# When ScalarE scales gathered rows, and how many semaphores announce them: a change to a fused transformer kernel

## The chip, the cores and the metric

The kernel runs on one core of a Trainium2 chip. The metric is device time in microseconds (us). Five engines of the core matter: TensorE (PE, matrix products; its weight loads are shown as PEld), VectorE (DVE), ScalarE (ACT), GpSimd (POOL, which here only issues gathers) and SyncE (SP, which issues plain transfers). Each engine works through its own instructions in order; semaphores tie them together.

## The reference, cut to what matters

The input is a signal x of shape (4, 64, 128, 64). It is turned into 4 sequences of 1024 tokens (16 patches for each of 64 variables). All widths are 64.

```python
h = tok(x, W)                                     # patches, real DFT, one linear map to 64
h = layernorm(h + attn(h, Wq, bq, Wk, bk, Wv, bv))  # causal, one head of 64
h = layernorm(h + ffn(h, ...))
# ffn: 8 heads; each token looks up keys and values in tables of 64*64 rows per head
q = (x @ Wq) * 64 ** -0.5                          # 8 heads of 64
scores, idx = topk(x @ Wq_pk against pk_keys, 16)  # two axes of 64 sub-keys, 16 best of each
final, ind = topk(all 256 sums of the two, 16)     # 16 table rows per token and head
w = softmax(final)
k = sum_k w * keys_table[ind];  v = sum_k w * values_table[ind]
out = causal_softmax(q k^T) v                      # over all tokens of the sequence
return out @ Wo
```

The weighted sum over 16 table rows per token and head is done in two ways. For heads 0 to 3 the 16 rows are gathered from memory, multiplied by their weights and added. For heads 4 to 7 the weights are spread over all 4096 table rows and multiplied with the table on TensorE (here called the dense product), with no gather.

## The kernel before

**Tiles.** The 4 sequences make 32 tiles of 128 tokens, 8 per sequence. Attention is causal, so a tile attends to `t % 8 + 1` blocks of 128 tokens: the first tile of a sequence is light and the eighth heavy. The pattern repeats four times.

**Steps.** Every engine's program is one loop over a step number `i` (from FIRST to LAST). A tile owns 32 steps (`SPAN`), and each piece of work has an offset in a table at the head of the file: tile t does it in step `32 * t + offset`. So all tiles overlap, and the order of the work on an engine is written out by hand. In this text "step 3" means every step with offset 3 modulo 32. Nothing but the semaphores holds two engines in the same step.

**The gathered heads.** POOL issues 16 indirect transfers per head (line 313), each bringing one table row of 128 floats (key and value side by side) to each of the 128 partitions. They go to the buffer `G`, which has room for two heads (`h % 2`). ACT multiplies each of the 16 parts by its weight (`scale_rows`, line 569, one instruction a row), DVE adds them up in `sum_rows` (lines 727 and 728, in steps 7, 14, 23 and 31 for heads 0 to 3), and this sum, `kv_summed`, lets POOL issue the head after next. `SCALE_AT` says in which steps ACT scales how many of the rows of each head; before the first row of a head it waits until all 16 transfers of the head have landed.

**The dense product.** PE expands scores into `psR` (lines 350 to 371), ACT takes two exponentials of 128x1024 in every fourth step (line 547, steps 0 modulo 4) and one Relu of 128x1024 in the steps that are 2 modulo 4 (`excess`, line 556, whose result PE adds back at line 371 two steps later), DVE selects (line 717), and PE multiplies with the table (line 409). When a head is done, ACT evicts the product from PSUM (`kvn[1]`, line 669) in steps 3, 11, 19 and 27.

**Attention.** For each of the nine score products of a tile: PE scores (line 328) in step s, DVE takes the row maximum (line 938), ACT takes the exponential with a row sum (`prob`, line 644) in step s+1, PE transposes it (line 333) and ACT copies the result to `pT` (line 579) in step s+2, PE multiplies with the values (line 339) in step s+3, and ACT scales the result into `on` (line 594) in step s+5. The score steps of the eight FFN heads are 10, 16, 20, 23, 27, 30, 2 and 6 (modulo 32), that of the first attention is 13. ACT also turns the summed keys into `kT` (line 624), the dense weights into `turned` (line 633; PE's part is line 446) and copies the router's scores `sims` (line 663, step 26).

In a step, ACT's order is: `on` and small copies, `kT`, `turned`, in even steps the scaling, `prob`, in odd steps the scaling, `big` (expand), then `pT` (ahead of or behind the exponentials or the Relu), `sims`, the eviction.

Of the kernel before, what the change touches and what calls it, by code (L numbers as in the profile page):

```python
# [32 lines left out]
GROUP = 4  # L33
# [27 lines left out]
EVICT_AT = [STEPS * (k + 1) - 1 + 2 * LAG for k in range(GROUP)]  # L61
SUM_AT = [7, 14, 23, 31]

SCALE_AT = [{3: 6, 5: 6, 6: 4}, {10: 4, 11: 6, 13: 6}, {19: 6, 21: 6, 22: 4}, {27: 6, 29: 6, 30: 4}]
TOKENS, PROJ, Y1, NORM1, X1T, SIMS, QUERIES, BACK, STORE, Y2, NORM2 = -61, -55, -46, -44, -41, -38, 7, 43, 47, 48, 52
KEYS0, PAIRS0, ROWS0 = (-37, -36, -35, -34), (-32, -31, -30, -29), (-23, -22, -21, -20)
KEYS1, PAIRS1 = (-28, -27, -26, -24), (-19, -18, -17, -16)
# [56 lines left out]
def build(nc, x, w_tok, w_qkv, w_pk, keys, w_q, table, dense, w_o, dft, ident_d, identb_d, nidentb_d, maskb_d, iota_d, hbase_d,  # L124
          sel_d, iota32_d, kconst_d, out):
    with ExitStack() as ctx:
# [6 lines left out]
        def sem(name):  # L133
            return ctx.enter_context(nc.semaphore(name))
# [104 lines left out]
        routed = sem("routed")  # L239
        split_ready = sem("split_ready")  # L240
        zr_ready = sem("zr_ready")
        gathered = [sem(f"gathered_{i}") for i in range(GROUP)]
        scaled = sem("scaled")
        kv_summed = sem("kv_summed")
        kv_evicted = sem("kv_evicted")
# [57 lines left out]
        @block.gpsimd  # L303
        def _(pool):
            for n in range(TILES * GROUP):
                t, h = divmod(n, GROUP)
                if h == 0:
                    pool.wait_ge(routed, t + 1)
                if n >= 2:
                    pool.wait_ge(kv_summed, n - 1)  # L310
                own(pool)
                for k in range(TOPK):
                    pool.indirect_dma_start(  # L313
                        G[:, h % 2, k, :], None, table, bass.IndirectOffsetOnAxis(idx[:, t % 2, h, k:k + 1], 0),
                    ).then_inc(gathered[h], 16)

        @block.tensor
        def _(pe):
# [214 lines left out]
        def _(act):  # L533
# [25 lines left out]
            def scale_rows(i):  # L559

                for h in range(GROUP):
                    done = 0
                    for at, rows in SCALE_AT[h].items():
                        t = tile_at(i, at)
                        if t is not None:
                            if done == 0:
                                act.wait_ge(gathered[h], 256 * (t + 1))
                            for k in range(done, done + rows):
                                last = nc.scalar.mul(G[:, h % 2, k, :], G[:, h % 2, k, :], wgt[:, t % 2, h, k:k + 1])  # L569
                            if done + rows == TOPK:  # L570
                                last.then_inc(scaled, 1)
                        done += rows
# [15 lines left out]
            for i in range(FIRST, LAST):  # L588
                item = ITEM.get(i - SCALED)
                if item and item[1] != OWN:  # L590
                    t, h = item
# [3 lines left out]
                t = tile_at(i, QUERIES + 1)  # L595
# [3 lines left out]
                t = tile_at(i, BACK + 1)  # L599
# [439 lines left out]
```

## Time and profile before

| what | value |
|---|---|
| time, median of 3 runs | 3044.49 us (3040.68 to 3048.09) |
| the profiled execution's own time | 3049.04 us |
| its span | 3047.2 us |
| PE busy | 2759.1 us (91%) |
| DVE busy | 2508.5 us (82%) |
| ACT busy | 2219.4 us (73%) |
| POOL busy | 2173.3 us (71%) |
| granted TensorE clock, mean | 0.966 |

A busy share is an average over stages. POOL's 71% needs care: it counts the gather instructions alone and leaves out the time between two of them in which the engine waits for nothing that the profile shows (called "issue"). The light and the heavy tiles of a sequence have to be read apart, and the rows below are taken from the second sequence: 897 to 1292 us are about its light tiles, 1292 to 1629 us its heavy ones and the start of the next sequence.

### The profile page before, as it was taken

How to read it: one execution, taken by the hardware profiler on the slowest of the kernel's cores; microseconds unless marked ns; L12 is line 12 of the kernel's file. 1: busy time of each engine (PE TensorE's matmuls, PEld its weight loads, DVE VectorE, ACT ScalarE, POOL GpSimd, SP SyncE). 2: the span in 40 equal slices, each digit the busy share in tenths (PEclk: the TensorE clock that was granted, in tenths of full speed). 3: DMA queues.
4: the chain of work that ended last, by engine and by line, in shares of the span. 5: the costliest groups of instructions: out<-in, count | busy, mean ns of one | idle time of the engine just before them, and what ended most of it. 6: DMA issues, size and time to landing. Idle time of an engine off the chain costs nothing.

```text
span 3047.2 us, 61767 instructions
## 1 busy us (share of the span) xinstructions
PE 2759.1 (91%) x19952; PEld 2001.2 (66%) x20208; DVE 2508.5 (82%) x9865; ACT 2219.4 (73%) x5187; POOL 2173.3 (71%) x2052
## 2 busy tenths in 40 slices
PE   3788999999998899999998889999999888999998
PEld 2456667776666666776766666776666666677666
DVE  5988888888788888888888888888888888888832
ACT  1567777777777777777777777778777777777774
POOL 0777777776677777777767777776667777777770
PEclk7799999999999999999999999999999999999998
DMA  4111211111111111111111111111111111111110
GB/s 161 52 56 56 58 52 52 54 55 50 47 51 57 56 56 56 56 49 52 52 50 56 57 50 55 55 58 53 54 43 52 57 57 55 57 49 47 46 50 9
DMA packets 77896, 166.56 MB, mean 55 GB/s; under 512 B 39421, under 2 KB 39870, under 8 KB 76990
## 3 DMA queue, kind: packets, MB, share of 16 engines
q0 software_dynamic: 65536, 134.35, 15.4%
q1 hardware_dynamic: 12038, 28.24, 2.8%
q8 instruction: 163, 2.67, 0.4%
q14 instruction: 159, 1.30, 0.1%
HBM read 161.40 MB, written 1.05 MB: 53 GB/s over the span
## 4 chain that ended last, share of the span: by engine, by line
PE 45%; POOL 20%; ACT 13%; issue 11%; DVE 9%; DMA 2%; DVEq 0%; ACTq 0%; SPq 0%
POOL G L313 20%; PE psW L409 13%; PE psS L328 8%; PE psM L339 7%; ACT G L569 4%; PE psR L350 4%; PE psR L356 3%; ACT ew L547 3%; PE psS L333 2%; ACT pT L579 2%; PE psR L371 2%; DMA G<-table,idx 1%; ACT prob L644 1%; DVE G L727 1%; DVE big L871 1%
## 5 line engine op out<-in xcount | busy, mean ns | idle before, releaser
L313 POOL DMA_INDIRECT G<-table,idx x2048 | 2173.1, 1061 | 805.5 <-issue 656.9
L409 PE MATMUL psW<-tab,ew 128*128 128x128 f32 x8192 | 1124.9, 285 | 51.1 <-ACT kvn L669 48.2
L409 PEld LDWEIGHTS psW<-tab,ew 128*128 128x128 f32 x8192 | 1022.9, 197 | 104.7 <-ACT kvn L669 58.3
L569 ACT ACTIVATE G<-G,wgt 128x128 f32<-128x128 f32 x2048 | 639.7, 392 | 129.6 <-DMA G<-table,idx 126.4
L547 ACT ACTIVATE ew<-psR 128x1024 f32<-128x1024 f32 x512 | 495.7, 1021 | 110.6 <-PE psR L357 108.4
L717 DVE SCALAR_TENSOR_TENSOR ew<-psR,ew 128x1024 f32<-128x1024 f32 x256 | 312.5, 1221 | 170.4 <-PE psR L357 158.1
L938 DVE TENSOR_REDUCE col<-psS 128x1 f32<-128x256 f32 (+7 forms) x288 | 216.6, 752 | 171.7 <-PE psS L329 169.0
L328 PE MATMUL psS<-kT,qT 64*128 64x512 f32 (+3 forms) x768 | 298.3, 495 | 53.8 <-ACT pT L579 52.2
L556 ACT ACTIVATE over<-psR,shift 128x1024 bf16<-128x1024 f32 x256 | 284.3, 1110 | 69.6 <-PE psR L357 69.0
L350 PE MATMUL psR<-turned,sel 64*128 64x512 bf16 x1024 | 316.8, 388 | 9.9 <-DVE ew L717 8.1
L351 PE MATMUL psR<-turned,sel 64*128 64x512 bf16 x1024 | 317.1, 388 | 0.0
L356 PE MATMUL psR<-turned,sel 64*128 64x512 bf16 x1024 | 315.8, 389 | 0.2
L357 PE MATMUL psR<-turned,sel 64*128 64x512 bf16 x1024 | 315.9, 389 | 0.0
L727 DVE TENSOR_TENSOR G<-G 128x1024 f32<-128x1024 f32 (+2 forms) x384 | 299.5, 780 | 10.9
L644 ACT ACTIVATE prob<-psS,col 128x256 f32<-128x256 f32 (+7 forms) x288 | 212.5, 738 | 122.0 <-DVE col L938 121.0
L339 PE MATMUL psM<-vs,pT 128*128 128x64 f32 x2304 | 292.9, 273 | 1.1 <-ACT pT L579 1.1
L339 PEld LDWEIGHTS psM<-vs,pT 128*128 128x128 f32 x2304 | 283.2, 195 | 3.4 <-ACT pT L579 1.5
L356 PEld LDWEIGHTS psR<-turned,sel 64*128 64x128 bf16 x1024 | 94.9, 93 | 254.1 <-PE psR L351 184.2
L594 ACT ACTIVATE on<-psM,col 128x64 f32<-128x64 f32 x256 | 80.0, 313 | 209.7 <-PE psM L339 208.9
L579 ACT COPY pT<-psS 128x256 f32<-128x256 f32 (+7 forms) x288 | 184.4, 640 | 61.6 <-PE psS L333 59.8
L333 PE MATMUL psS<-ident,prob 128*128 128x128 f32 x1296 | 204.7, 286 | 19.9 <-ACT prob L644 19.9
L328 PEld LDWEIGHTS psS<-kT,qT 64*128 64x128 f32 x768 | 131.7, 186 | 133.9 <-issue 128.1
(132 smaller groups left out, 3863.4 us busy)
## 6 DMA issues: line engine op xcount, KB each, us to landing
G<-table,idx POOLq DMA_INDIRECT x2048, 2.5
xin<-x SPq DMA_DIRECT2D x32, 512.0 KB
tab<-dense SPq DMA_DIRECT2D x4, 2048.0 KB, 15.5
out<-y SPq DMA_DIRECT2D x32, 32.0 KB
tab<-w_tok SPq DMA_DIRECT2D x1, 576.0 KB
iota<-iota_d SPq DMA_DIRECT2D x1, 256.0 KB
iota<-iota_d SPq DMA_DIRECT2D x1, 224.0 KB
kT<-w_pk SPq DMA_DIRECT2D x1, 128.0 KB, 7.0
```

What stands on the lines that cost most here:

```text
L313: pool.indirect_dma_start(G[:, h % 2, k, :], None, table, bass.IndirectOffsetOnAxis(idx[:, t % 2, h, k:k + 1], 0),).then_inc(gathered[h], 16)
L328: pe.matmul(dst[:, at * P:(at + width) * P], q, keys_[:, at * P:(at + width) * P], start=True, stop=not last)
L339: last = pe.matmul(psM[:, 0:D], pT[:, j * P:(j + 1) * P], values(j), start=(j == 0), stop=(j == n - 1))
L350: pe.matmul(bank[:, 0:512], sel[0:D, 2 * which, :], one, start=first, stop=False).then_inc(halves[which], 1)
L351: pe.matmul(bank[:, 512:1024], sel[D:P, 2 * which + 1, :], two, start=first, stop=False).then_inc(halves[which], 1)
L356: pe.matmul(bank[:, 0:512], sel[D:P, 2 * which, :], two, start=False, stop=True).then_inc(products[which], 1)
L357: pe.matmul(bank[:, 512:1024], sel[0:D, 2 * which + 1, :], one, start=False, stop=True).then_inc(products[which], 1)
L409: last = pe.matmul(psW[:, 0:KV], ew[beta // 2 % EW][:, beta % 2, q * P:(q + 1) * P], tab[k][:, c, :], start=(c == 0), stop=(c == CHUNKS - 1))
L547: nc.scalar.activation(ew[n % EW][:].rearrange("p s k -> p (s k)"), psR[n % RING][:], ACT.Exp).then_inc(e_ready, 1)
L569: last = nc.scalar.mul(G[:, h % 2, k, :], G[:, h % 2, k, :], wgt[:, t % 2, h, k:k + 1])
L717: nc.vector.scalar_tensor_tensor(out=weights, in0=psR[n % RING][:], scalar=15.5, in1=weights, op0=ALU.is_le, op1=ALU.mult).then_inc(w_read ...
L727: link(nc.vector.tensor_tensor(rows[:, 0:half], rows[:, 0:half], rows[:, half:2 * half], ALU.add))
```

## The change

There are two semaphores for each gathered head now instead of one. The first eight transfers of the head count up the first, the last eight the second (8 transfers x 16 = 128 per tile). ACT waits for the first before row 0 and for the second before row 8.

`SCALE_AT` is rewritten. Before, the 16 rows of a head were scaled in three groups, of 6, 6 and 4 rows (head 1: 4, 6, 6), in steps 3, 5, 6 / 10, 11, 13 / 19, 21, 22 / 27, 29, 30. Now they are scaled in four groups of 4 rows, in steps 1, 2, 5, 6 / 9, 10, 13 (8 rows) / 17, 18, 21, 22 / 25, 26, 29, 30. The sums on DVE keep their steps. The instructions on PE and DVE keep their order; POOL's keep theirs too, with another semaphore.

```diff
--- before.py
+++ after.py
@@ -61,7 +61,7 @@
 EVICT_AT = [STEPS * (k + 1) - 1 + 2 * LAG for k in range(GROUP)]
 SUM_AT = [7, 14, 23, 31]
 
-SCALE_AT = [{3: 6, 5: 6, 6: 4}, {10: 4, 11: 6, 13: 6}, {19: 6, 21: 6, 22: 4}, {27: 6, 29: 6, 30: 4}]
+SCALE_AT = [{1: 4, 2: 4, 5: 4, 6: 4}, {9: 4, 10: 4, 13: 8}, {17: 4, 18: 4, 21: 4, 22: 4}, {25: 4, 26: 4, 29: 4, 30: 4}]
 TOKENS, PROJ, Y1, NORM1, X1T, SIMS, QUERIES, BACK, STORE, Y2, NORM2 = -61, -55, -46, -44, -41, -38, 7, 43, 47, 48, 52
 KEYS0, PAIRS0, ROWS0 = (-37, -36, -35, -34), (-32, -31, -30, -29), (-23, -22, -21, -20)
 KEYS1, PAIRS1 = (-28, -27, -26, -24), (-19, -18, -17, -16)
@@ -239,7 +239,7 @@
         routed = sem("routed")
         split_ready = sem("split_ready")
         zr_ready = sem("zr_ready")
-        gathered = [sem(f"gathered_{i}") for i in range(GROUP)]
+        gathered = [[sem(f"gathered_{i}_{half}") for half in range(2)] for i in range(GROUP)]
         scaled = sem("scaled")
         kv_summed = sem("kv_summed")
         kv_evicted = sem("kv_evicted")
@@ -312,7 +312,7 @@
                 for k in range(TOPK):
                     pool.indirect_dma_start(
                         G[:, h % 2, k, :], None, table, bass.IndirectOffsetOnAxis(idx[:, t % 2, h, k:k + 1], 0),
-                    ).then_inc(gathered[h], 16)
+                    ).then_inc(gathered[h][k // 8], 16)
 
         @block.tensor
         def _(pe):
@@ -563,8 +563,8 @@
                     for at, rows in SCALE_AT[h].items():
                         t = tile_at(i, at)
                         if t is not None:
-                            if done == 0:
-                                act.wait_ge(gathered[h], 256 * (t + 1))
+                            if done % 8 == 0:
+                                act.wait_ge(gathered[h][done // 8], 128 * (t + 1))
                             for k in range(done, done + rows):
                                 last = nc.scalar.mul(G[:, h % 2, k, :], G[:, h % 2, k, :], wgt[:, t % 2, h, k:k + 1])
                             if done + rows == TOPK:
```

The first place is ACT in steps 17 to 20 of a tile with 7 blocks (width 896): `prob` of head 1, the Relu, `pT`, `kT`, the eviction `kvn`, `turned`, the exponentials. Before:

```order
 L644 ACTIVATE prob,col<-psS,col 128x896
 L556 ACTIVATE over<-psR,shift 128x1024
 L579 COPY pT<-psS 128x896
 L621 COPY vs<-kvn 128x64
 L624 COPY kT<-psM 64x128
 L569 ACTIVATE G<-G,wgt 128x128 x6
 L669 ACTIVATE kvn<-psW,zr 128x128
 L633 COPY turned<-psM 128x512
 L547 ACTIVATE ew<-psR 128x1024 x2
```

And after:

```order
 L644 ACTIVATE prob,col<-psS,col 128x896
 L569 ACTIVATE G<-G,wgt 128x128 x8
 L556 ACTIVATE over<-psR,shift 128x1024
 L579 COPY pT<-psS 128x896
 L621 COPY vs<-kvn 128x64
 L624 COPY kT<-psM 64x128
 L669 ACTIVATE kvn<-psW,zr 128x128
 L633 COPY turned<-psM 128x512
 L547 ACTIVATE ew<-psR 128x1024 x2
```

Six scaled rows have left the place behind `kT` and ahead of the eviction; eight (four of step 17, four of step 18) stand ahead of the Relu and `pT`.

The second place is ACT in steps 11 to 14 of the same tile, where before there are two groups of six rows of head 1:

```order
 L594 ACTIVATE on<-psM,col 128x64
 L644 ACTIVATE prob,col<-psS,col 128x896
 L569 ACTIVATE G<-G,wgt 128x128 x6
 L669 ACTIVATE kvn<-psW,zr 128x128
 L602 COPY oT<-psM 128x512
 L579 COPY pT<-psS 128x896
 L547 ACTIVATE ew<-psR 128x1024 x2
 L623 COPY vs<-kvn 128x64
 L624 COPY kT<-psM 64x128
 L569 ACTIVATE G<-G,wgt 128x128 x6
 L633 COPY turned<-psM 128x512
```

And after:

```order
 L594 ACTIVATE on<-psM,col 128x64
 L644 ACTIVATE prob,col<-psS,col 128x896
 L669 ACTIVATE kvn<-psW,zr 128x128
 L602 COPY oT<-psM 128x512
 L579 COPY pT<-psS 128x896
 L547 ACTIVATE ew<-psR 128x1024 x2
 L623 COPY vs<-kvn 128x64
 L624 COPY kT<-psM 64x128
 L569 ACTIVATE G<-G,wgt 128x128 x8
 L633 COPY turned<-psM 128x512
```

Nothing is scaled between `prob` of step 11 and the exponentials of step 12 any more; the group behind `kT` has grown to eight rows.

## Rows read from the trace of the kernel before

**Rows 1.** The page: shares of the chain by engine, and the group of gathers.

```profile
PE 45%; POOL 20%; ACT 13%; issue 11%; DVE 9%; DMA 2%; DVEq 0%; ACTq 0%; SPq 0%
...
L313 POOL DMA_INDIRECT G<-table,idx x2048 | 2173.1, 1061 | 805.5 <-issue 656.9
```

**Rows 2.** Busy time (and instructions) by stretch: light tiles, then heavy.

```profile
897.00:1292.00 395.00, 359.65 (x2637) 259.51 (x2672) 343.11 (x1430) 301.98 (x731) 306.93 (x290) 0.97 0.20 56
1292.00:1629.00 337.00, 322.04 (x2354) 235.67 (x2380) 283.37 (x1030) 251.79 (x566) 238.51 (x225) 0.99 0.17 50
```

**Rows 3.** The gathers of 897 to 1292 us: durations, POOL's idle time, ACT's waits.

```profile
L313 POOL DMA_INDIRECT G<-table,idx x290: 940/944/2413, 896.5 to 1291.2; - x145
...
  issue: 88.4, 290
...
  ACT G L569: 30.5, 13
```

**Rows 4.** Waits on POOL and ACT from 1292 to 1629 us: total, times, longest.

```profile
POOL G L313 <- DVE kvn L728: 21.7, 6, 5.8
...
ACT on L594 <- PE psM L339: 38.2, 22, 2.9
...
ACT G L569 <- DMA G<-table,idx: 0.3, 1, 0.3
```

**Rows 5.** POOL and DVE in order of time: a gather beside line 871.

```profile
1139.74 2.27 DVE L871 TENSOR_TENSOR big<-code,iota 128x4096 uint16<-128x4096 uint16 x1
1140.42 2.41 POOL L313 DMA_INDIRECT G<-table,idx  x1 [0.30 <-issue]
```

**Rows 6.** ACT, steps 27 to 29 of tile 12: start, us, what, [idle before].

```profile
1250.96 1.86 ACT L569 ACTIVATE G<-G,wgt 128x128 f32<-128x128 f32 x6 [2.29 <-DMA G<-table,idx]
...
1256.30 1.86 ACT L569 ACTIVATE G<-G,wgt 128x128 f32<-128x128 f32 x6
```

**Rows 7.** ACT, head 1's first and third group, tile 12; then tile 13's first.

```profile
1203.46 1.28 ACT L569 ACTIVATE G<-G,wgt 128x128 f32<-128x128 f32 x4 [1.78 <-DMA G<-table,idx]
...
1212.05 1.86 ACT L569 ACTIVATE G<-G,wgt 128x128 f32<-128x128 f32 x6
...
1292.30 1.28 ACT L569 ACTIVATE G<-G,wgt 128x128 f32<-128x128 f32 x4 [0.30 <-DMA G<-table,idx]
```

**Rows 8.** Waits on PE from 1292 to 1629 us: total, times, longest.

```profile
PE psS L328 <- ACT pT L579: 7.1, 7, 1.3
PE psM L446 <- ACT kT L624: 3.1, 5, 0.9
```

**Rows 9.** ACT and PE, two of these waits in tile 14 (steps 14 and 23).

```profile
1398.64 0.26 ACT L624 COPY kT<-psM 64x128 f32<-64x128 f32 x1
1399.04 0.38 PE L446 MATMUL psM<-identb,spl 128*128 128x128 bf16 x4 [0.86 <-ACT kT L624]
...
1425.86 1.74 PE L328 MATMUL psS<-kT,qT 64*128 64x512 f32 x4 [1.04 <-ACT pT L579]
```

**Rows 10.** ACT, steps 17 to 19 of tile 14.

```profile
1410.36 0.19 ACT L644 ACTIVATION_READ_ACCUMULATOR prob<-psS,col 128x1 f32 x1
1411.45 1.11 ACT L556 ACTIVATE over<-psR,shift 128x1024 bf16<-128x1024 f32 x1 [0.89 <-PE psR L357]
1412.46 0.90 ACT L579 COPY pT<-psS 128x896 f32<-128x896 f32 x1
...
1413.42 0.25 ACT L624 COPY kT<-psM 64x128 f32<-64x128 f32 x1
```

**Rows 11.** PE, step 20 of tile 14.

```profile
1413.97 0.39 PE L446 MATMUL psM<-identb,spl 128*128 128x128 bf16 x4
```

**Rows 12.** ACT, step 26 of tile 14; then PE's next score product.

```profile
1434.78 1.11 ACT L556 ACTIVATE over<-psR,shift 128x1024 bf16<-128x1024 f32 x1
1435.79 1.01 ACT L663 COPY sims<-psS 128x1024 f32<-128x1024 f32 x1
...
1437.65 1.77 PE L328 MATMUL psS<-kT,qT 64*128 64x512 f32 x4
```

## The prediction

> **What bounds the kernel now.** I read the page first, then the busy time by stretch, then the waits of each stretch, and last the order of time at the places where the change acts.
>
> The page's chain is shared out: PE 45%, POOL 20%, ACT 13% [rows 1]. A mixed chain like this means that the bound changes along the program. The stretches show how. From 897 to 1292 us POOL issues 290 gathers in 395 us, one every 1.36 us, so 87 us for the 64 of a tile [rows 2]. In that stretch POOL's idle time is 88.4 us over 290 gaps, 0.30 us each, all "issue": it never waits for anybody [rows 3]. ACT does wait for it: 30.5 us in 13 waits. So the light tiles are paced by POOL. From 1292 to 1629 us it is the other way round: ACT waits 0.3 us for a gather, POOL waits 21.7 us in 6 times for the sum that frees its buffer, and PE is busy 322 of 337 us [rows 2, 4]. The heavy tiles are paced by PE.
>
> Why this matters: POOL may run ahead of the steps until it waits for a sum, and may fall behind them until ACT waits for a row. Between the two limits it has some room. In every sequence it uses all of it: it is early at the end of the heavy tiles, late at the end of the light ones. Time won by making the room larger is won once per sequence, four times in all; nothing that ACT, PE or DVE gain inside the light tiles counts, because the next gather stops it.
>
> **Part 1: ACT asks for the rows later.** The last gather wait of the light stretch that is longer than noise is 2.29 us, in step 27 of tile 12, for head 3; behind it comes one of 0.30 us in tile 13 [rows 6, 7]. From there on PE paces. After the change step 25 needs only the first eight rows of that head, and all 16 are needed in step 29. In the trace step 29's group starts at 1256.30 and step 27's at 1250.96 [rows 6]: 5.3 us in which the engines may be further on for the same gather. The other heads: head 1's last rows move from step 10 to step 13, 1203.46 to 1212.05, 8.6 us [rows 7]. Heads 0 and 2 move by two steps like head 3. So the room grows by 5.3 us at least and 8.6 us at most. I take 5.3 plus the 0.3 us wait that disappears, as head 3 decides: 5.6 us, times four, 22 us.
>
> Can the new first wait (rows 0 to 7, in steps 1, 9, 17, 25) take this back? It is tighter than the second only where POOL needs less time for its last eight gathers than ACT from the first group to the third. Eight gathers take 8 x 1.36 = 10.9 us. From step 25 to 29 are four steps, and head 1's three steps took 8.6 us, waits and all, so four are 10 to 11.5 us. That is a draw for head 3, and head 1, whose four steps are the longest, has 8.6 - 5.6 = 3.0 us in reserve. Bounds: no loss, or 1 us of the 5.6. I take none.
>
> Does the sum still come in time for POOL? The last row now comes in step 5, 13, 21 or 29 and the sum stands one or two steps behind; POOL is then 21 us (16 x 1.36) in the next head's gathers. Yes.
>
> The eight-row signals themselves: the same 2048 transfers, the same order, no further instruction on POOL. Zero. ACT gets one more wait a head and one more group; a group of six takes 1.86 us and one of four 1.28 us [rows 6, 7], so a row costs 0.29 us and the start of a group 0.1 us. Four more groups in three of four heads are 0.3 us of ACT a tile, and ACT is idle a quarter of the time.
>
> **Part 2: heavy tiles, what leaves the path to PE.** In the 337 us of the heavy stretch PE waits 7.1 us in seven times for `pT` and 3.1 us in five times for `kT` [rows 8]. I followed each back on ACT.
> - The `pT` waits stand in steps 23 and 30. ACT's chain ahead is `on`, `prob`, scaling in step 21 (six rows) and 22 (four), `pT`; or the exponentials, scaling in step 29 (six rows), `pT`. The groups of six become four: 2 x 0.29 = 0.58 us less in front of each wait, which is 1.04 us in the row shown [rows 9]. Six such waits: 3.5 us.
> - The `kT` waits stand in steps 6 and 14. The chain is `on`, `prob`, six rows in step 3 or 11, eviction, exponentials, `kT`. The six rows (1.75 us) go away, more than the waits are long (0.86 us in the row shown [rows 9]); so all 3.1 us.
>
> Together 6.6 us a sequence.
>
> **Part 3: what is put in the path.** In light tiles it is hidden behind POOL's pace; in tiles of 7 and 8 blocks it isn't.
> - Steps 17 and 18: eight rows now stand between `prob` and the Relu. They take 8 x 0.29 = 2.35 us. ACT is idle 0.89 us there [rows 10], so the Relu, `pT` and `kT` come 1.45 us later. PE's line 446 in step 20 starts at 1413.97 and `kT` ends at 1413.42 + 0.25 = 1413.67 [rows 10, 11]. Where PE does wait for `kT`, it starts 0.14 us behind it (1398.64 + 0.26 against 1399.04 [rows 9]); so 0.16 us is spare. Cost 1.3 us in each of the two heaviest tiles, and I put 0.4 us on the first light tile behind them, which has a longer gap: 3.0 us.
> - Step 26: four rows (1.2 us) stand between `kT` and the Relu and so ahead of `sims`. `sims` ends at 1436.80, PE's scores, which write the same bank, start at 1437.65 [rows 12]: 0.7 us are spare, 0.45 us is lost. Three tiles: 1.4 us.
> - Steps 1, 2, 9: their rows stand ahead of `on` of step 3 or 11, for which ACT waits for PE anyway (38.2 us in 22 times, 1.7 us each [rows 4]); 2.35 us are added in steps 1 and 2 in front of waits of up to 2.9 us. Zero. Step 25's four rows end before the transposed probabilities arrive. Step 13 has two rows more, 0.58 us: between 0 and 0.58 us a tile; I take 0.
>
> Together 4.4 us a sequence, so parts 2 and 3 leave 2.2 us, and 7 us over the four (the last sequence has no next tile behind it).
>
> **The sum.** 22 + 7 = 29 us less. The profiled execution took 3049.0 us, its span is 3047.2: 3020 us. Against the median of the runs shown, 3044.5, it is 3015.5; I write 3016.
>
> **POOL's pace, and a rule weighed against it.** At 0.94 us a gather and 0.30 us between two [rows 3], 64 gathers would take 79.7 us; they take 87. The difference is made where a gather meets a long DVE instruction: beside line 871 (2.27 us, from 1139.74 to 1142.01) the gather that began at 1140.42 ended at 1142.83, 1.47 us late [rows 5]. How late depends on where in the DVE instruction the gather begins, so a shift of the steps by 5 us against the gathers can make POOL's pace better or worse. I estimate 1 us a tile either way, with mean zero. The Trainium skill (SBUF — State Buffer, section "Who interferes with whom") says that a DVE instruction with two inputs in SBUF and a GpSimd instruction that reads SBUF hold a shared port in turn, each for its whole length. By that rule POOL, which has no pause in the light tiles, meets each such DVE instruction wherever the steps stand, and the pace stays: 87 us and part 1 whole; the row agrees with the blocking but shows that its length varies, so I keep the 1 us as a rival.
>
> **Rivals.**
> - *Room and no toll* (the losses of part 3 are hidden): 3049 - 22 - 26 = 3001, 2997 against the median. For it: kT's spare time is read off models of PE's ends. Against it: at line 446 the spare time is 0.16 us. 12%.
> - *No change*: the first-half wait or a slower POOL takes part 1 back. If each of the 20 light tiles costs POOL 1 us more, as estimated above, 20 us are given back and 9 remain; if the first-half wait takes another 1 us a sequence, 5: 3044 in the profiled execution, 3039 to 3044 against the median. For it: POOL's delays vary. Against it: nothing gives them a sign. 13%.
> - *Slower*: the toll on ACT in the heavy tiles. If steps 17 and 18 cost their full 2.35 us and step 26 its 1.2 us in each of some 14 PE-paced tiles (337 us are 3.4 of them, four times), and the relief of part 2 doesn't show since PE then waits elsewhere, that is 3.5 x 14 = 49 us against 22: 3076 in the profiled execution, 3071 against the median. It decides from 22 / 14 = 1.6 us a PE-paced tile. Against it: the gaps in the light tiles of this stretch, and that my count is 1.3 us in two tiles out of three. 11%.
> - *More room* (the eight-row waits spread the delay so that 8.6 us are won): 4 x 3 = 12 us more, 3004 against the median. This is the lower end of the forecast, not a case beside it.
>
> **How the numbers follow.** The forecast has 64%, with a range of its own from 3003 to 3030: part 1 between 4.6 and 8.6 us a sequence, part 2 less part 3 between -1 and +5. The range for 8 in 10 takes in the first rival and the better half of the second: 2996 to 3040. About 0.2% (6 us) is what a measurement of this kernel can tell from no change. Faster by more: 64 + 12 + 2 of the second rival = 78%; within: its other 11%; slower: 11%.
>
> **What would show it.** Part 1: in the light stretches POOL stays without a wait and a tile's 64 gathers still take 87 us; POOL's waits for the sum, 21.7 us in the second heavy stretch, shrink by about 5 us; ACT's waits for gathers stand ahead of steps 5, 13, 21, 29 or 1, 9, 17, 25 and no longer ahead of evictions. Part 2: PE's waits for `kT` in steps 6 and 14 vanish and those for `pT` halve. Part 3: a new wait of PE for `kT` in step 20 of tiles with 7 and 8 blocks, 1.3 us. The prediction is wrong if the light tiles' pace moves, if head 3's wait isn't the last, or if PE's total wait for ACT in the heavy stretch rises from 10 us.

## The result, and the profile after

| | before | changed |
|---|---|---|
| median | 3044.1 us (3040.68 to 3048.09, 4 runs) | 3016.22 us (3014.55 to 3020.16, 4 runs) |
| profiled execution, span | 3049.04, 3047.2 us | 3014.55, 3012.8 us |
| granted TensorE clock in it, mean | 0.966 | 0.973 |

The median of before is 3044.1 us here, from four runs, and was 3044.49 from three. The ratio is 0.991, with a 95% interval of 0.9893 to 0.9927: 28 us less. The forecast was 3016. Run again on another chip, beside the experiments below, the changed kernel stood at 0.9905 (0.9888 to 0.9922). The two profiled executions differ by 34.5 us, 6.6 us more than the medians, because that of before was slower than all four runs in the table and that of the changed kernel was the fastest of its own.

The page of the changed kernel, the lines that answer to [rows 1]:

```profile
PE 41%; DVE 20%; ACT 16%; POOL 11%; issue 10%; DMA 2%; DVEq 0%; ACTq 0%; SPq 0%
...
L313 POOL DMA_INDIRECT G<-table,idx x2048 | 2184.4, 1067 | 761.8 <-issue 644.0
...
L569 ACT ACTIVATE G<-G,wgt 128x128 f32<-128x128 f32 x2048 | 647.4, 394 | 44.5 <-DMA G<-table,idx 41.2
```

POOL's share of the chain has fallen from 20% to 11%, and POOL's idle time outside "issue" from 148.6 us (805.5 - 656.9) to 117.8. A gather costs about the same (1061 ns in the mean before, 1067 after). PE's waits for ACT's eviction ahead of the dense product (line 409), 48.2 us in 27 times before, are gone: ACT now waits for rows in other steps than those of the evictions.

The light tiles first. These are the 256 gathers of tiles 9 to 12 of the changed kernel, in the view of [rows 3]:

```profile
L313 POOL DMA_INDIRECT G<-table,idx x256: 940/944/2881, 889.2 to 1239.8; - x128
...
  issue: 78.0, 256
...
  ACT G L569: 8.6, 8
```

POOL still never waits there, and needs 351.8 us for four tiles (889.2 to 1241.0), 88.0 us each; before, the same four tiles took 351.9 us (897.8 to 1249.7). The pace is untouched. ACT's waits for gathers in them are 8.6 us; before, 28.5.

Now PE's waits in the heavy tiles of the changed kernel, 1275 to 1608 us, against [rows 8]:

```profile
PE psM L446 <- ACT kT L624: 5.1, 8, 1.0
PE psS L328 <- ACT pT L579: 3.0, 6, 0.6
PE psM L339 <- ACT turned L633: 1.7, 3, 0.6
...
PE psS L328 <- ACT sims L663: 0.8, 3, 0.3
```

The waits for `pT` have halved, those for `kT` have grown, and two small ones are new. All four together are 10.6 us; the two of before were 10.2.

To see where the 34.5 us were won I took a landmark, the start of ACT's copy to `qT` (once a tile, step 8), and subtracted its time in the changed kernel's trace from that in the trace before. "Light" is the growth of this lead from tile 8k to tile 8k + 4 of a sequence (from the start of the program in the first), "heavy" from there to the next sequence, or to the end:

```
kernel (short for)                      light, 4 sequences         heavy, 4 sequences
changed                                 7.3   4.9   4.7   4.5       1.3   1.4   0.7   9.8
changed, other chip (r_after)           6.8   4.9   3.1   2.1       2.0   1.3   0.6   7.7
e1 whole waits, new steps             -13.7 -16.2 -14.1 -16.2      -0.1  -0.1  -1.0   4.5
e2 old steps, halves                    6.7   4.2   4.4   2.9       0.7  -5.3  -0.3   8.4
e3 head 3's third group in step 27     -0.1  -1.8   2.3   0.8       4.8   4.7   2.2  10.7
e4 fewer tolls                          5.3   1.1   0.9   3.3       6.9   7.0   7.0  14.2
b2 more                                 7.3   2.0   2.5   5.3      11.5  11.9  10.8  16.9
b3 head 2 later                         4.1   1.9   4.3   3.5      12.0  11.8  10.0  18.1
t1 before, ring of five halves          4.7   8.6   9.7  10.3       0.0   1.6  -3.5   3.6
t2 b2 with the ring                    10.3  14.6  14.4  14.7      11.8  11.0  10.8  18.8
p1 before, 15 gathers                  20.0  15.4  15.7  16.6      -0.1   1.2  -0.9   2.7
p2 changed, 15 gathers                 19.6  14.6  15.1  14.8       1.9   2.1   1.3   9.8
c1 turn later                           3.1   3.2   4.1   1.4      -0.4  -2.4  -0.4   8.1
```

The changed kernel wins 21.4 us in the four light stretches and about 1 us in each of the first three heavy ones, and 9.8 in the last. Every row is taken against one and the same trace of before, and the two rows of the changed kernel are up to 2.4 us apart in one figure; so a difference of 2 us in one stretch says little.

Two things in the table come with TensorE's granted clock (1.00 is full speed, 2.4 GHz; a mean under it says that a part of the stretch ran at 1.2 GHz). The 9.8 us are 3.1 in tile 28 (landmark to landmark), 3.7 in tiles 29 and 30, and 3.0 from tile 31 to the end. In tiles 29 and 30 both traces have a clock of 1.00. In tile 28 it is 0.98 before and 1.00 after (PE busy 88.1 and 86.4 us), and from tile 31 on 0.88 and 0.90 (95.9 and 93.4 us). So 6.1 of the 9.8 us stand where the trace of before had the lower clock; whether the change has a part in that, no run shows. Only kernels with the steps and the wait of before stay under 4 us in this column (t1 3.6, p1 2.7), so it isn't the same for all kernels. And e2's -5.3 stands in tiles 12 and 14, at 0.98 and 0.97, where the traces of before and of the changed kernel have 1.00. In e2's own next sequence the same two tiles have 1.00 as well, and there they are 5.7 us shorter, 4.5 us of it PE's busy time. The light stretches are less open to this, since POOL sets their time and not PE.

### The profile page after: what moved, and what is told of

It is laid out like the page before. It is cut to its first block, busy times and chain, and to the rows that moved or that the text cites. A ratio compares the mean times of both kernels' runs of the same rounds, so it can differ in the third digit from the quotient of the medians.

```text
span 3012.8 us, 61767 instructions
## 1 busy us (share of the span) xinstructions
PE 2737.3 (91%) x19952; PEld 1980.9 (66%) x20208; DVE 2505.1 (83%) x9865; ACT 2233.3 (74%) x5187; POOL 2184.6 (73%) x2052
## 4 chain that ended last, share of the span: by engine, by line
PE 41%; DVE 20%; ACT 16%; POOL 11%; issue 10%; DMA 2%; DVEq 0%; ACTq 0%; SPq 0%
POOL G L313 11%; PE psW L409 10%; PE psM L339 7%; PE psS L328 7%; ACT G L569 5%; PE psR L350 4%; ACT ew L547 3%; PE psR L356 3%; ACT pT L579 2%; DVE G L727 2%; DVE big L871 2%; PE psM L519 2%; PE psS L333 2%; PE psR L371 2%; DVE ew L717 2%
## 5 line engine op out<-in xcount | busy, mean ns | idle before, releaser
L313 POOL DMA_INDIRECT G<-table,idx x2048 | 2184.4, 1067 | 761.8 <-issue 644.0
L409 PE MATMUL psW<-tab,ew 128*128 128x128 f32 x8192 | 1102.9, 281 | 0.0
L409 PEld LDWEIGHTS psW<-tab,ew 128*128 128x128 f32 x8192 | 1003.9, 194 | 49.8 <-issue 49.6
L569 ACT ACTIVATE G<-G,wgt 128x128 f32<-128x128 f32 x2048 | 647.4, 394 | 44.5 <-DMA G<-table,idx 41.2
L727 DVE TENSOR_TENSOR G<-G 128x1024 f32<-128x1024 f32 (+2 forms) x384 | 299.3, 779 | 10.9
L339 PEld LDWEIGHTS psM<-vs,pT 128*128 128x128 f32 x2304 | 281.5, 194 | 20.8 <-issue 19.3
```

The costliest lines, as they stand in the source:

```text
L313: pool.indirect_dma_start(G[:, h % 2, k, :], None, table, bass.IndirectOffsetOnAxis(idx[:, t % 2, h, k:k + 1], 0),).then_inc(gathered[h][k ...
L339: last = pe.matmul(psM[:, 0:D], pT[:, j * P:(j + 1) * P], values(j), start=(j == 0), stop=(j == n - 1))
L409: last = pe.matmul(psW[:, 0:KV], ew[beta // 2 % EW][:, beta % 2, q * P:(q + 1) * P], tab[k][:, c, :], start=(c == 0), stop=(c == CHUNKS - 1))
L727: link(nc.vector.tensor_tensor(rows[:, 0:half], rows[:, 0:half], rows[:, half:2 * half], ALU.add))
```

## The experiments

Three chips were used: one for e1 to e4, one for r_after, p1, p2 and b2, one for t1, t2, b3 and c1. Each ratio is to runs of the kernel before on the same chip (medians there 3050.9, 3049.5 and 3048.5 us); kernels of different chips are compared by these ratios.

| kernel | median, us | ratio, 95% interval |
|---|---|---|
| e1_whole_waits | 3100.5 | 1.0164 (1.0147 to 1.0181) |
| e2_halves_alone | 3035.8 | 0.9957 (0.9941 to 0.9974) |
| e3_head3_early | 3026.7 | 0.9924 (0.9907 to 0.9940) |
| e4_less_toll | 3003.5 | 0.9844 (0.9824 to 0.9863) |
| r_after | 3021.9 | 0.9905 (0.9888 to 0.9922) |
| p1_before_15 | 2976.7 | 0.9756 (0.9735 to 0.9776) |
| p2_after_15 | 2968.8 | 0.9732 (0.9712 to 0.9751) |
| b2_more | 2980.8 | 0.9769 (0.9752 to 0.9787) |
| t1_before_ring | 3014.9 | 0.9904 (0.9868 to 0.9940) |
| t2_more_ring | 2942.0 | 0.9652 (0.9623 to 0.9681) |
| b3_head2 | 2983.7 | 0.9796 (0.9765 to 0.9826) |
| c1_turn_later | 3031.4 | 0.9942 (0.9923 to 0.9961) |

**e1: the new steps, the old wait.**

```diff
-                            if done % 8 == 0:
-                                act.wait_ge(gathered[h][done // 8], 128 * (t + 1))
+                            if done == 0:
+                                act.wait_ge(gathered[h][0], 128 * (t + 1))
+                                act.wait_ge(gathered[h][1], 128 * (t + 1))
```

> The changed kernel's four groups in steps 1, 2, 5, 6 and so on, but ACT waits for all 16 rows of a head before row 0, as before the change. Theory (room): what counts is how late in the steps the last gather of a head is asked for. Here that is two steps earlier than before the change for heads 0, 2 and 3 (steps 1, 17, 25 instead of 3, 19, 27) and one step earlier for head 1, so about 5 us are lost once per sequence: 3044 + 4 x 5 = 3064 us, 3057 to 3072. ACT waits for gathers before the first groups, over 30 us in a sequence's light tiles. Rival (placement): the gain came from taking the scaling away from the steps with exponentials and evictions; then this kernel stands near the changed one, 3016 to 3025.

Measured: 50 us slower than before, not 20. The sign refutes the placement rival: the same steps are 2.6% apart with and without the eight-row signals. The size refutes a part of my theory. In tiles 9 to 12 (911.6 to 1274.5 us) both sides wait now:

```profile
ACT G L570 <- DMA G<-table,idx: 26.9, 11, 6.2
POOL G L313 <- DVE kvn L729: 12.8, 4, 5.0
```

In the kernel before and the changed one POOL never waits in these tiles. Both limits are met within these tiles, and the loss comes in every light tile: the four take 90.7 us each instead of 88. I read this as a room that has become smaller than the unevenness of the four heads; that reason is argued, the two waits and the pace are measured. "Once per sequence" holds only while the room is larger than that.

**e2: the old steps, the new wait.** The changed kernel with the old table, and the wait right at rows 0 and 8:

```diff
-SCALE_AT = [{1: 4, 2: 4, 5: 4, 6: 4}, {9: 4, 10: 4, 13: 8}, {17: 4, 18: 4, 21: 4, 22: 4}, {25: 4, 26: 4, 29: 4, 30: 4}]
+SCALE_AT = [{3: 6, 5: 6, 6: 4}, {10: 4, 11: 6, 13: 6}, {19: 6, 21: 6, 22: 4}, {27: 6, 29: 6, 30: 4}]
-                            if done % 8 == 0:
-                                act.wait_ge(gathered[h][done // 8], 128 * (t + 1))
                             for k in range(done, done + rows):
+                                if k % 8 == 0:
+                                    act.wait_ge(gathered[h][k // 8], 128 * (t + 1))
```

> The old groups of 6, 6 and 4 rows in their old steps, with the two semaphores a head: ACT waits for the first before row 0 and for the second right before row 8. Theory (room): row 8 is now asked for in the second group, two steps later than before for heads 0, 2 and 3 (5.3 us and two rows, 5.9) and one step and four rows later for head 1 (3.2 + 1.2 = 4.4 us), which then decides. Gain 4 x 4.4 to 5.6 = 18 to 22 us: 3022 to 3027, without any of the placement. Rival (placement): no gain, 3040 to 3048.

Measured: 0.9957, 13 us: the signals bring a gain with no row moved, clear of the rival, but under the 18 to 22 us expected. The profiled run has 18.2 us in its light stretches, and 41.6 of ACT's 44.5 us of gather waits stand before row 8 of head 1, the head that was to decide. That run is the fastest of four, though (3027.3 us, the others 3034.7 to 3040.0), and the -5.3 us in its second heavy stretch go with the clock, as said above, not with the edit. The 13 us are therefore not split into parts here.

**e3: head 3 asks again in step 27.**

```diff
-... {25: 4, 26: 4, 29: 4, 30: 4}]
+... {25: 4, 26: 4, 27: 4, 30: 4}]
```

> The changed kernel, with head 3's third group in step 27 instead of 29 (25, 26, 27, 30). All other heads as changed. Theory (head 3's second half decides the room): head 3's rows 8 to 15 are asked for in step 27, where before the change all 16 were, so most of the 5.3 us a sequence goes again: 3016 + 4 x 4 to 5 = 3032 to 3036. The last gather wait of each light stretch stands in step 27. Rival (the room is set by all heads or by the first halves, which wait in the changed kernel's trace in step 25): within 5 us of the changed kernel, 3014 to 3021.

Measured: 0.9924 against 0.9905 for the changed kernel, intervals that overlap. By its total the rival was right; by its parts it wasn't. The light stretches gain 1.2 us together instead of 21.4: the room is gone with head 3's two steps. That head 3 decides is also in ACT's waits: 86.8 of its 100.1 us for gathers stand before row 8 of head 3. The heavy ones gain 2 to 5 us instead of 1, since step 29, where `pT` follows, is free of scaling: PE's waits for `pT` in the heavy stretch are halved once more,

```profile
PE psS L328 <- ACT pT L579: 1.4, 3, 0.6
```

where the changed kernel has 3.0 us in six. Two effects of one edit cancel in great part.

**e4: fewer tolls.**

```diff
-SCALE_AT = [{1: 4, 2: 4, 5: 4, 6: 4}, {9: 4, 10: 4, 13: 8}, {17: 4, 18: 4, 21: 4, 22: 4}, {25: 4, 26: 4, 29: 4, 30: 4}]
+SCALE_AT = [{1: 4, 2: 4, 5: 4, 6: 4}, {9: 4, 10: 4, 13: 4, 14: 4}, {18: 4, 19: 4, 21: 4, 22: 4}, {25: 4, 27: 4, 29: 4, 30: 4}]
```

> Other steps for some first and last groups of the changed kernel: head 1 in 9, 10, 13, 14 (four rows each), head 2 in 18, 19, 21, 22, head 3 in 25, 27, 29, 30. The last rows are asked for in the same steps as in the changed kernel, so the room is the same. Theory (the toll of part 3, read from the changed kernel's trace): in each heavy tile PE no longer waits for kT in step 20 (1.0 us, two tiles a sequence), for sims in step 27 (0.27 us, three) and for turned in step 15 (0.59 us, three): 4.6 us a sequence, 18 us in all, 2998 us (2993 to 3006). Rival (another wait stands right behind each of them): no more than 5 us, 3011 to 3018.

Measured: 0.9844, 0.0061 under the changed kernel on its other chip, 19 us; 18 were expected. That the two agree so well is in part luck: by the table the heavy stretches win 22 us more than the changed kernel's, and the light ones win 6 to 11 us less, for a reason that no run shows. From 1240 to 1600 us the waits for `turned` and `sims` are gone, and that for `kT` is back to steps 6 and 14:

```profile
PE psS L328 <- ACT pT L579: 3.6, 7, 0.6
PE psM L446 <- ACT kT L624: 3.2, 6, 0.9
```

**r_after, p1 and p2: one gather less a head.** r_after is the changed kernel again. In p1 and p2 POOL issues rows 0 to 14 alone after the first two heads, so row 15 of the buffer keeps older data and the sum is another one; ACT's wait (in p1 that for the head, in p2 that for the second eight) counts one row less.

```diff
-                for k in range(TOPK):
+                for k in range(TOPK if n < 2 else TOPK - 1):
```

> The changed kernel itself once more, beside its relatives on one chip. 0.991 of the kernel before (0.989 to 0.993), as in its first runs. Against it e3 (head 3's third group in step 27) stood at 0.9924 on another chip; if the changed kernel is at 0.991 here too, that edit costs about 4 us.

> The kernel before, issuing 15 instead of 16 gathers for each head after the first two; row 15 keeps older data, all else is as before. It measures how much POOL's pace costs: POOL needs 4 x 1.36 = 5.4 us less a tile. Theory (POOL paces the light tiles): 4 to 5 light tiles a sequence become up to 5.4 us shorter, until the ACT waits of some 30 us a sequence are used up: 20 to 27 us a sequence, 3044 - 80 to 108 = 2936 to 2964 us. Rival (the gather waits are idle time that another wait would fill): under 30 us of gain, above 3014.

> The same in the changed kernel: 15 gathers a head. In its trace ACT waits for gathers only 9 to 13 us in a sequence's light tiles (before: 30 to 33), though the tiles are hardly shorter. Theory A (the change made the light tiles' own work slower, as ACT's rows now stand ahead of what PE needs, and POOL's pace hides it): the gain is 9 to 13 us a sequence at most, 3016 - 36 to 52 = 2964 to 2980 us, and this kernel is no faster than the kernel before with 15 gathers. Theory B (POOL's pace is the only limit of the light tiles, its wait only shows elsewhere): 80 us or more, at or under 2936.

Measured: r_after 0.9905. By the medians p1 takes 73 us less than before, p2 53 us less than r_after. One gather of 16 less is worth 15 to 20 us in each light stretch and nothing in a heavy one (the table above): that is POOL pacing the light tiles, shown by changing POOL's work alone. My 80 to 108 us for p1 were too many: in the second sequence tiles 9 and 10 win the full 5.4 us or so and tile 11 wins 3.4, where I had counted on four to five tiles. Over the whole run ACT still waits 26.3 us for gathers in p1, and next to nothing in p2, where POOL has left the chain; first p1, then p2 (shares of the chain, and ACT's idle time ahead of the scaling as the last number):

```profile
PE 49%; DVE 27%; ACT 14%; issue 8%; POOL 2%; DMA 0%; DVEq 0%; ACTq 0%; SPq 0%
...
L569 ACT ACTIVATE G<-G,wgt 128x128 f32<-128x128 f32 x2048 | 639.6, 392 | 29.5 <-DMA G<-table,idx 26.3
```

```profile
PE 46%; DVE 27%; ACT 18%; issue 8%; DMA 0%; DVEq 0%; ACTq 0%; SPq 0%
...
L569 ACT ACTIVATE G<-G,wgt 128x128 f32<-128x128 f32 x2048 | 647.5, 395 | 3.2
```

p2 wins no more light time than p1 (64.1 against 67.7 us), though the changed steps with 16 gathers win 21.4 us. So the forecast of theory A holds for the light stretches: the room gained by the change and cheaper gathers draw on one and the same reserve. It is small: with POOL out of the way the later light stretches of p2 win 10 us more than those of the changed kernel, 2.5 us a tile. Two clauses of A don't hold as written. p2 is 8 us faster than p1 (2968.4 to 2969.8 against 2972.9 to 2979.9 us), in the heavy stretches. And the light time of the two is nearly the same, so it isn't shown that the new steps made the light tiles' own work slower.

**b2 and b3: less in front of PE.** Against e4, head 2 in steps 18, 19, 20, 21 and head 3 in 25, 27 and 30 (eight rows); in b3 head 2 in 18, 19, 21, 23.

```diff
-..., {18: 4, 19: 4, 21: 4, 22: 4}, {25: 4, 27: 4, 29: 4, 30: 4}]
+..., {18: 4, 19: 4, 20: 4, 21: 4}, {25: 4, 27: 4, 30: 8}]
```

> Steps 1, 2, 5, 6 / 9, 10, 13, 14 / 18, 19, 20, 21 (four rows each) and 25, 27 (four), 30 (eight). Against e4_less_toll no row is scaled in steps 22 and 29, where pT follows directly, and head 3's rows 8 to 15 are asked for a step later, head 2's a step earlier. Theory: PE's two waits for pT (0.5 us each in some three tiles a sequence) go, 12 us in all, and the room stays or grows: 0.9844 of the kernel before becomes 0.980 (0.978 to 0.983). Rival (rows in step 20 hold up the exponentials, eight rows in step 30 the Relu and the sum): 0.984 to 0.990.

> b2_more with head 2 in steps 18, 19, 21 and 23 instead of 18, 19, 20, 21: its rows 8 to 15 are asked for a step later, and step 22, where pT follows, stays free of scaling. In b2_more's trace ACT waits 4.2 to 4.4 us for row 8 of head 2 in step 20, in three tiles of a sequence, and it is the last gather wait of the stretch. Theory: the room grows by up to a step, 1 to 2.5 us a sequence: ratio 0.9769 less 0.002, 0.973 to 0.977. Rival (the rows of step 23 come right ahead of the sum, DVE and with it PE wait): 0.978 to 0.983.

Measured: b2 0.9769, better than expected; b3 0.9796, in the range of the rival and not of the theory, and no better than b2 (its interval reaches b2's). In b2's heavy stretch (1240 to 1600 us) PE waits no more for `pT`, `turned` or `sims`:

```profile
PE psM L446 <- ACT kT L624: 3.2, 6, 0.9
PE psR L350 <- DVE ew L717: 1.9, 1, 1.9
PE psR L371 <- issue: 1.3, 8, 0.2
```

The first three heavy stretches win 11 us against the kernel before and 10 against the changed one, where the waits that are gone account for 7.4 (the changed kernel's 10.6 less the 3.2 that stay); where the rest comes from was not looked into. In b3 one wait takes the place of another: PE waits 32.9 us over the run for `pT` ahead of the sims product in step 26, which in b2 is 3.7 us in 6 times, but b2 has 46.9 us of waits for `on` at line 420 that b3 lacks. POOL paces these light tiles in both. The rival's own reason, a late sum, is not seen: DVE waits for scaled rows 5.2 us over the run in b3 and 5.0 in b2.

**t1 and t2: a larger room at the other end.** `G` holds five halves of a head. The first eight gathers of a head may start when the head three before it is summed up:

```diff
+                    if k == 0 and n >= 3:
+                        pool.wait_ge(kv_summed, n - 2)
+                    if k == 8 and n >= 2:
+                        pool.wait_ge(kv_summed, n - 1)
-                        G[:, h % 2, k, :], None, table, ...
+                        G[:, (2 * n + k // 8) % 5, k % 8, :], None, table, ...
```

> The kernel before, with room for five halves of a head in G instead of four: the first eight gathers of a head wait for the sum of the head three before it, the last eight for that of two before it. ACT's steps and waits are as before the change. Two small constant tensors share the space of others. Theory (room): POOL may be eight gathers, 10.9 us, further ahead at the end of the heavy tiles, so the light tiles' waits on ACT (30 us a sequence) begin later: 4 x 10.9 = 43 us, 3001 us, ratio 0.986 (0.983 to 0.990). POOL's waits for sums, 79 us in all before, fall by half. It enlarges the room at its other end, with no row moved on ACT. Rival (placement on ACT made the gain): ratio 0.995 to 1.0.

> b2_more's steps with the five halves. Theory: the light tiles of b2_more still hold 62 us of ACT's waits for gathers, 15 a sequence, so of the 10.9 us a sequence most come in: 0.9769 less 0.010 to 0.014, 0.963 to 0.967. Rival (the light tiles are at their own pace by now and the gather waits only show it): 0.974 to 0.978.

Measured: t1 0.9904 (expected 0.983 to 0.990, so at its edge), t2 0.9652, as expected. In t1 no row on ACT has moved, and its light stretches win 8.6, 9.7 and 10.3 us in sequences 2 to 4, for the 10.9 us of room added. In tiles 8 to 12 ACT's waits for gathers shrink (30.5 us before), and POOL goes without a wait:

```profile
POOL G L317 <- issue: 90.5, 297, 0.3
ACT G L574 <- DMA G<-table,idx: 17.6, 9, 4.8
```

POOL's waits for sums were to fall by half. By the profile's label they fell from 79.3 to 71.6 us over the run. But in the heavy tiles of before some gaps of up to 5.7 us are put down to "issue", where a gap of the light tiles has 0.3 us, and t1 has none of these; with all gaps over 0.4 us counted it is 123.6 before, 75.3 in the changed kernel and 71.6 in t1.

The first sequence, which has no heavy tiles ahead in which POOL could get further on, wins 4.7 only. t2 adds the same room to b2: 9 to 13 us more in each later light stretch. Those stretches then take 83.0 to 83.2 us a tile, where p2, with 15 gathers, takes 83.0, so t2 has won the whole reserve with all 16. It is the best version, 3.5% faster than before, where the change made 0.9%.

**c1: PE's transposes a step later.**

```diff
-TURN_AT = [-2, 6, 14, 20]
+TURN_AT = [-2, 7, 15, 20]
```

> The changed kernel with PE's transposes of the dense weights (line 446) in steps 7 and 15 instead of 6 and 14, nothing else. The forecast had PE's waits for kT in steps 6 and 14 vanish with the rows that no longer stand ahead; they stayed at 0.40 and 0.86 us. Theory: kT stands behind two exponentials that wait for PE's own product of the same step, so PE waits for a round trip in which no scaled row is; a step later PE has other work first, and the 1.2 us in some three tiles a sequence go, up to 15 us in all: ratio 0.991 less 0.002 to 0.005. Rival: the copy to turned comes later in turn and holds up PE's next use of the bank (psM) or the key products of step 8 and 16: 0.991 to 1.0.

Measured: 0.9942, slower than the changed kernel and in the rival's range. From 1260 to 1600 us line 446 waits less for `kT`, and for another ACT instruction instead:

```profile
PE psM L446 <- ACT on L594: 7.0, 8, 1.9
...
PE psM L446 <- ACT kT L624: 2.0, 2, 1.0
```

The waits for `kT` of the two moved steps did go (two of 1.0 us, as in step 20, are left), and larger ones for `on` came in their place. That `psM`, which all these products share, is what hands the wait on is the rival's reading; no run separates it from the order on ACT.

## Why the prediction was right, point by point

- *POOL paces the light tiles, PE the heavy ones*: right. p1 and p2 show it by POOL's work alone; the light tiles' pace is 88.0 us in both kernels, where I had 87.
- *Part 1, the room, 22 us*: right in place, and in size by one trace of two. The profiled light stretches gave 21.4 us, and 16.9 on the other chip; a later sequence gave 4.5 to 4.9 us, and there 2.1 to 4.9, where I had 5.6 and a lower bound of 4.6. That it is the room and not ACT's new order is shown from three sides: e1 takes the late waits away and loses, e2 has them alone and gains, t1 enlarges the room on POOL's side and gains 8.6 to 10.3 us in each later sequence for 10.9. e3 shows that head 3 decides. POOL's waits for sums in the second heavy stretch (1292 to 1629 us in both traces) fell from 21.7 to 15.1 us; I had said by about 5.
- *First-half waits as a draw*: it fell to the side that costs. Head 3 decides, but by its first half: of ACT's 41.2 us of gather waits 20.8 stand before row 0 of head 3 and 5.2 before its row 8, and the last one of each sequence is before its row 0. I took no loss and 1 us as the bound; what is missing of the 5.6 us is 0.7 to 1.1 us, and up to 3.5 on the other chip. In tile 12 the first group waits for the eighth row and the third doesn't wait:

```profile
1230.94 1.28 ACT L569 ACTIVATE G<-G,wgt 128x128 f32<-128x128 f32 x4 [0.53 <-DMA G<-table,idx]
...
1242.64 1.28 ACT L569 ACTIVATE G<-G,wgt 128x128 f32<-128x128 f32 x4
```

- *Part 2, `pT`*: right. The groups of six rows in steps 21 and 29 became groups of four, and the waits of 7.1 us became 3.0; I had 3.5 us less.
- *Part 2, `kT` in steps 6 and 14, 3.1 us a sequence*: this step failed. None of it came; the wait in step 14 of tile 14 is 0.86 us as before [rows 9]. The six rows in step 11 did leave the place ahead of the exponentials, but they had filled a wait. These are ACT's instructions there in the changed kernel:

```profile
1377.05 0.36 ACT L669 ACTIVATE kvn<-psW,zr 128x128 f32<-128x128 f32 x1
1377.30 0.59 ACT L602 COPY oT<-psM 128x512 f32<-128x512 f32 x1
1379.53 0.91 ACT L579 COPY pT<-psS 128x896 f32<-128x896 f32 x1 [1.65 <-PE psS L333]
1380.34 1.95 ACT L547 ACTIVATE ew<-psR 128x1024 f32<-128x1024 f32 x2
1382.15 0.26 ACT L623 COPY vs<-kvn 128x64 f32<-128x64 f32 x1
1382.42 0.26 ACT L624 COPY kT<-psM 64x128 f32<-64x128 f32 x1
```

  and PE's that wait for the last:

```profile
1382.83 0.38 PE L446 MATMUL psM<-identb,spl 128*128 128x128 bf16 x4 [0.86 <-ACT kT L624]
```

  `pT` of step 12 waits 1.65 us for PE's transposes of the same step, and `kT` stands behind it and the exponentials. I had followed the chain back through ACT's instructions until I met the rows, and had not asked whether ACT, without them, would wait for PE. In the trace before there is no idle time at that place: the rows took 1.75 us, the wait that they hid is 1.65. But PE's own rows there say it. Its transposes end at 1395.71, and `pT` starts at 1395.75, so with PE as it was `pT` could have started 0.04 us earlier at most:

```profile
1394.73 0.98 PE L333 MATMUL psS<-ident,prob 128*128 128x128 f32 x7
...
1395.75 0.91 ACT L579 COPY pT<-psS 128x896 f32<-128x896 f32 x1
```

- *Part 3, step 20*: right in mechanism, 1.0 us where I had 1.3, in the two heaviest tiles. The eight rows and the wait:

```profile
1394.82 2.44 ACT L569 ACTIVATE G<-G,wgt 128x128 f32<-128x128 f32 x8
1397.16 1.10 ACT L556 ACTIVATE over<-psR,shift 128x1024 bf16<-128x1024 f32 x1
```

```profile
1399.50 0.38 PE L446 MATMUL psM<-identb,spl 128*128 128x128 bf16 x4 [1.00 <-ACT kT L624]
```

- *Part 3, step 26*: 0.27 us three times where I had 0.45. *Step 13's two more rows*: I took the lower end, 0; they cost the upper one, 0.59 us in each heavy tile, as PE waits for `turned`. e4 has both removed.
- *My signs of being wrong*: the pace stayed and head 3's wait is the last, but the third sign came, if narrowly. PE's waits for ACT in the heavy stretch were not to rise from 10 us, and are 10.6 where they were 10.2. Part 2 and part 3 together cancel in the waits, where I had 2.2 us of relief.
- *The sum*: parts 2 and 3 were to leave 2.2 us a sequence and left about 1 in three of them. The missing relief (3.1) and the toll of step 13 (1.7) are 4.8 us a sequence too much in my sum; smaller tolls (0.6 + 0.6 us) and 0.6 us more relief at `pT` make up a part. Besides, four times 2.2 is 8.8 and not the 7 that I wrote, and my reason for taking less, the last sequence's missing next tile, would have made it more. The last sequence gave 9.8 us, which no step of mine foresaw, 6.1 of them where before had the lower clock. That the median came out at 3016 to the microsecond is therefore luck: the light stretches stand on a mechanism that is shown, the heavy ones reached their sum by errors that cancel.

Why did ACT's gather waits in the light tiles fall by 20 us a sequence while the time fell by 5? POOL fixes the length of these tiles, so the idle time of ACT and PE only moves. From 897 to 1292 us of both traces ACT's waits for PE ahead of the exponentials grew from 14.7 to 24.1 us and those ahead of `on` from 10.3 to 17.1. And POOL's pace now reaches PE another way. PE's new waits for `pT` ahead of the sims product in step 26 (25.2 us in 14 times over the run) each stand right behind ACT's wait for the first half of head 3 in step 25, 14 of 14 (15 of 15 on the other chip), as here in tile 11:

```profile
1141.68 1.28 ACT L569 ACTIVATE G<-G,wgt 128x128 f32<-128x128 f32 x4 [1.89 <-DMA G<-table,idx]
1142.86 0.56 ACT L579 COPY pT<-psS 128x512 f32<-128x512 f32 x1
...
1143.57 1.39 PE L481 MATMUL psS<-msim,x1T 64*128 64x512 f32 x4 [2.41 <-ACT pT L579]
```

I had said that step 25's rows end before they are in the way; that holds in the heavy tiles, where no gather is waited for. No run took these waits away by themselves.

What remains open: what share of the 28 us goes with the clock (on the second chip the mean granted clock is 0.963 to 0.971 in the 11 runs of before and 0.972 to 0.979 in the six of the changed kernel), whether it differs because PE waits less, and the 3 of 10 us that b2 wins in a heavy stretch beyond the waits that went.

## What to carry to other kernels

Where two engines are coupled through a ring of buffers and take turns in setting the pace, look at both ends, the wait for a free buffer and the wait for data. In this kernel the distance between them paid once for each change of the pace, at either end alike, as long as neither side met both within one round (e1 shows the other case). Splitting a completion signal widens it without memory, and the more so the later the first read of each half stands; here the first half's read then set the limit. And when work is taken out from ahead of an instruction, ask what that instruction waits for next, before the time is booked.

## What the runs showed of the hardware that was not expected

A gather's issue took 0.94 us where nothing long stood beside it, and up to 2.88 us where it met a long VectorE instruction with two inputs. The longest of the changed kernel's 256 gathers above, with its neighbour:

```profile
951.99 2.27 DVE L871 TENSOR_TENSOR big<-code,iota 128x4096 uint16<-128x4096 uint16 x1
952.20 2.88 POOL L313 DMA_INDIRECT G<-table,idx  x1 [0.30 <-issue]
```

It ends 0.82 us behind the VectorE instruction. So does the gather of [rows 5], which began 0.47 us later in that instruction and took 0.47 us less. In the traces of both kernels each of the 64 instructions of line 871 holds up one gather in this way, which ends 0.81 to 0.82 us behind it wherever it began. A gather that began within 0.02 us of the instruction's start took its 0.94 us, and the next one was held up.

Without such delays the light tiles would hardly be paced by POOL. That is an estimate: 64 gathers at 0.94 us and 0.30 us between two are 79.4 us, less than the 83.0 us that a light tile takes in p2 and t2; no run removed the delays.

The pace was 88.0 us a tile in both kernels, though the steps had moved by 5 us against the gathers. By the rule in the Trainium skill (SBUF — State Buffer, section "Who interferes with whom") that such a VectorE instruction and a GpSimd instruction that reads SBUF hold a shared port in turn, POOL would meet each of these instructions wherever the steps stand. For line 871 the traces agree, 64 of 64. The pace isn't fixed by that all the same: in tiles 9 to 12 of c1 and t1, where POOL never waits for a sum either, it is 88.9 and 89.0 us. So the 1 us a tile that I allowed for is not refuted; it only didn't come between the two kernels compared here.
